# Two cross attentions rewritten with keys as score rows; in the first one a single fp32 product of probabilities and values

**Profiler page.** How to read it: one execution, slowest core, us unless ns; L and a number is a source line. 1 busy time by engine, 2 the same in 40 slices (tenths; PEclk the granted TensorE clock), 3 DMA queues, 4 the chain that set the end, 5 groups by cost and what they waited for, 6 DMA issues and landing times.

```text
span 1340.8 us, 20172 instructions
## 1 busy us (share of the span) xinstructions
PE 1258.1 (94%) x7600; PEld 1042.7 (78%) x7600; DVE 733.5 (55%) x1568; ACT 667.9 (50%) x1617; POOL 130.1 (10%) x114
## 2 busy tenths in 40 slices
PE   6999999999999897899999999999999877999996
PEld 4988888978978665588889788888978677778772
DVE  5465565446556254235644464456445467778782
ACT  4355454346546244225544453345345447778771
POOL 0000000000002000000000000000000004565560
PEclk9999999999999999999999999999999979999997
DMA  7011111031031546021010310111025266888820
GB/s 238 1 33 40 55 41 56 1 95 40 1 95 62 182 134 215 14 63 40 9 48 1 103 55 1 60 43 56 1 64 191 101 202 242 300 297 294 304 77 9
DMA packets 73772, 129.41 MB, mean 97 GB/s; under 512 B 6712, under 2 KB 19771, under 8 KB 73420
## 3 DMA queue, kind: packets, MB, share of 16 engines
q1 hardware_dynamic: 73676, 128.11, 28.9%
HBM read 127.77 MB, written 0.33 MB: 96 GB/s over the span
## 4 chain that ended last, share of the span: by engine, by line
PE 83%; DVE 7%; ACT 5%; issue 3%; DMA 1%; SPq 0%; POOL 0%; POOLq 0%; DVEq 0%; ACTq 0%
PE banks L479 15%; PE banks L480 14%; PE banks L481 14%; PE banks L690 8%; PE banks L1462 4%; PE banks L637 4%; PE banks L722 4%; PE banks L1522 3%; ACT prob L786 2%; PE banks L985 2%; PE banks L1502 2%; PE banks L1487 1%; PE banks L1488 1%; PE banks L715 1%; PE banks L1492 1%
## 5 line engine op out<-in xcount | busy, mean ns | idle before, releaser
L807 DVE TENSOR_TENSOR pt_lo<-banks,pt_hi 128x512 fp32r<-128x512 f32 (+1 forms) x272 | 182.4, 671 | 159.9 <-ACT pt_hi L794 159.8
L794 ACT ACTIVATE pt_hi<-banks 128x512 fp32r<-128x512 f32 (+1 forms) x272 | 159.6, 587 | 159.7 <-PE banks L690 158.0
L786 ACT ACTIVATE prob<-banks,stat 128x448 f32<-128x448 f32 (+1 forms) x288 | 185.4, 653 | 13.0 <-DVE stat L874 13.0
L868 DVE TENSOR_REDUCE stat<-banks 128x1 f32<-128x448 f32 (+1 forms) x288 | 175.7, 639 | 11.9 <-PE banks L481 11.8
L690 PE MATMUL banks<-const,prob 128*128 128x128 f32 x1056 | 160.8, 274 | 20.5 <-ACT prob L786 16.9
L479 PE MATMUL banks<-pt_hi,v_hi 128*128 128x256 f32 x528 | 174.1, 330 | 2.6 <-DVE heads L902 2.6
L690 PEld LDWEIGHTS banks<-const,prob 128*128 128x128 f32 x1056 | 128.2, 141 | 51.1 <-issue 26.2
L480 PE MATMUL banks<-pt_lo,v_hi 128*128 128x256 f32 x528 | 148.8, 282 | 0.0
L481 PE MATMUL banks<-pt_hi,v_lo 128*128 128x256 f32 x528 | 148.8, 282 | 0.0
L479 PE MATMUL banks<-k_hi,q_hi 128*128 128x448 f32 (+1 forms) x288 | 116.1, 403 | 2.5 <-ACT prob L786 2.5
L479 PE MATMUL banks<-wv_hi,ctx_hi 128*128 128x256 f32 x392 | 111.1, 283 | 2.2 <-DVE wv_lo L807 1.7
(11 more groups left out here) (268 smaller groups left out, 2356.1 us busy)
## 6 DMA issues: line engine op xcount, KB each, us to landing
s_w<-s_in SPq DMA_DIRECT2D x36, 1024.0 KB, 5.5
ring<-Wq SPq DMA_DIRECT2D x64, 256.0 KB, 3.4
ring<-Wo SPq DMA_DIRECT2D x64, 256.0 KB, 3.0
s_w<-s_out SPq DMA_DIRECT2D x16, 1024.0 KB, 5.5
m_wo<-m_wo SPq DMA_DIRECT2D x32, 256.0 KB, 3.0
s_acum<-acum_rows SPq DMA_DIRECT2D x16, 512.0 KB, 6.1
e_w<-e_w SPq DMA_DIRECT2D x6, 1024.0 KB, 9.6
prob<-ctxT SPq DMA_DIRECT2D x4, 896.0 KB, 10.1
```

The costliest lines, as they stand in the source:

```text
L786: nc.scalar.activation(prob[:, slot, o:o + w], banks[:, c, 0:w], ACT.Exp, bias=stat[:, slot, 10:11], accum_out=stat[:, slot, c:c + 1]).the ...
L794: nc.scalar.activation(pt_hi[:, n % 3, 0:w], bank[:, 0:w], ACT.Copy).then_inc(self.sem("p_hi"), 1)
L807: return nc.vector.tensor_tensor(out, in0, hi.bitcast(F32), ALU.subtract)
L868: nc.vector.tensor_reduce(stat[:, slot, 5 + c:6 + c], banks[:, c, 0:self.cuts[c]], AX.X, ALU.max).then_inc(self.sem("max_step"), 1)
```

**Old kernel.**

| what | value |
|---|---|
| median of three runs | 1344.51 us |
| profiled execution, its own time / its span | 1342.59 us / 1340.8 us |
| PE, DVE, ACT, POOL busy | 94%, 55%, 50%, 10% of the span |
| first cross attention | about 0 to 459 us |
| second cross attention | about 569 to 1068 us |
| PE, DVE, ACT, POOL busy in 250 to 350 us (layer 0) | 97.48, 53.64, 51.10, 0.00 us of 100 |
| PE, DVE, ACT, POOL busy in 800 to 900 us (layer 1) | 98.24, 47.18, 39.42, 0.00 us of 100 |
| granted TensorE clock in both stretches | 1.00 of full |

**Computes.**

```python
# x: [1, 128, 512], ctx: [1, 2048, 512]; 32 query heads of width 128
# layer 0: 4 key/value heads; its keys come from the context and the tokens (2176 keys, 17 tiles of 128)
# layer 1: 8 key/value heads, biases on all projections; 2048 keys, 16 tiles
q = (query @ Wq + bq).reshape(B, L, NKV, G, HDIM)
k_, v_ = jnp.split(kv @ Wkv + bkv, 2, axis=-1)
scores = jnp.einsum('blkgd,bmkd->bkglm', q, k) * scale
attn = jax.nn.softmax(scores, axis=-1)
o = jnp.einsum('bkglm,bmkd->blkgd', attn, v).reshape(B, L, NHEAD * HDIM)
x = x + (o @ Wo + bo)
...
x = x + attn0(ln(x));  x = x + ffn0(ln(x))
x = x + xattn1(ln(x), ctx)
x = x + attn1(ln(x));  x = x + ffn1(ln(x))
```

**Patch.** Four heads that share their keys form a group, eight groups a layer. The keys are now the weights and the queries of the group the moving side, so a score tile has 128 keys as rows and 4 x 128 query columns (S), and the exponentials go into the next product without being turned. ScalarE copies each score tile into one of 17 slots (KEEP); VectorE keeps a running maximum over tiles (MAX). At the end of a group the maximum is turned (TURN), reduced (NEG), spread over the partitions by a matmul (ROW), and VectorE adds its negative to each tile (SUB) before ScalarE's EXP. GpSimd, unused in these stages before, adds up the exponentials (SUM), and in layer 1 makes their low parts (LO); in the last group of layer 1 VectorE and TensorE do these two. A matmul with ones adds over partitions (END), a 512-wide reciprocal and a product finish the group (INV, OUT). In layer 0 values and probabilities are not split: one fp32 matmul per tile and group (PVW). In layer 1 the three passes stay, 512 wide. Queries are projected straight into columns (QA, QB), without a turn. The ring of weight tiles goes from 5 to 4.

```diff
-RING = 5
-LAG = 2
+RING = 4
+GROUPS = 8
+SLOTS = 17
+SCORE_BANKS = 3
+OUT_BANK, MAX_BANK, WORK_BANKS, SUM_BANK = 3, 4, (5, 6, 7), 0
+DELAY = 3
...
+    def boundary(g, h, leftover):
+
+        o = [("INV", g)] if g >= 0 else []
+        if h + 1 < GROUPS:
+            o += [("QA", h + 1)]
+        o += leftover + [("TURN", h)]
+        if h + 1 < GROUPS:
+            o += [("QB", h + 1)]
+        o += [("NEG", h)]
+        if g >= 0:
+            o += [("OUT", g)]
+        o += [("ROW", h), ("SUB", h, 0)]
...
+    for g in range(GROUPS):
+        h = g + 1
...
+        for i in range(tiles + DELAY):
+            k = i - DELAY
+            scored = ahead and 0 <= k < tiles
...
+            if scored:
+                plan += [("S", h, k)]
+            if 1 <= i <= tiles and not whole:
+                plan += [("HI", g, i - 1)]
+            if i < tiles:
+                plan += [("EXP", g, i)]
+            if scored:
+                plan += [("KEEP", h, k)]
+            if 1 <= i <= tiles and whole:
+                plan += [("SUM", g, i - 1)]
+            elif 1 <= i <= tiles:
+                plan += [("SUM", g, i - 1), ("LO", g, i - 1)] if ahead else [("LOV", g, i - 1)]
+            if i + 1 < tiles:
+                plan += [("SUB", g, i + 1)]
+            if scored:
+                plan += [("MAX", h, k)]
+            if 1 <= i <= tiles and whole:
+                plan += [("PVW", g, i - 1)]
+            if 2 <= i <= tiles + 1 and not whole:
+                plan += [("PV" if ahead else "PVS", g, i - 2)]
+            if i == tiles + 1 and (ahead or whole):
+                plan += [("END", g)]
+        if ahead:
+            plan += boundary(g, h, [(V, k) for k in values])
...
+                    elif kind == "PVW":
...
+                        pe.matmul(banks[:, OUT_BANK, :], v_whole[:, tile, kv * P:(kv + 1) * P], scores[:, u % SLOTS, :],
+                                  start=(tile == 0), stop=(tile == self.tiles - 1)).then_inc(self.sem("pv"), 1)
...
+                    elif kind == "INV":
...
+                        nc.vector.reciprocal(inv_row[:], banks[:, SUM_BANK, :] if on_pe else self.end_bank
+                                             ).then_inc(self.sem("e_inv"), 1)
...
+            def pool(self, pool):
+                def visit(e, t):
+                    if e[0] == "LO":
...
+                        nc.gpsimd.tensor_tensor(pt_lo[:, u % 3, :], scores[:, u % SLOTS, :],
+                                                pt_hi[:, u % 3, :].bitcast(F32), ALU.subtract
+                                                ).then_inc(self.sem("p_lo"), 1)
+                    elif e[0] == "SUM":
...
+                            pool.wait_ge(self.sem("sums"), t.at("sums"))
+                            ins = nc.gpsimd.tensor_tensor(total[:], total[:], s, ALU.add)
+                        ins.then_inc(self.sem("sums"), 1)
...
+            cross[0].pool(pool)
             mla_pool_weights(pool)
             ln_pool(pool, 1)
```

More of the change, by code:

```diff
@@ L76, in part @@
     return bass.ds(start, size)
-RING = 5
-LAG = 2
[L87 to L199, removed]
-        return o
[L203 to L207, removed]
@@ new lines, with attention_plan, first_scores @@
+RING = 4
[4 more added lines that the diff above has]
+DELAY = 3
+def attention_plan(layer, tiles, per_kv, per_pair):
+    chunks, value_steps = (tiles + 3) // 4, (tiles + 1) // 2
+    whole = layer == 0
+    V = "VW" if whole else "V"
+    def first_scores(c):
+        units = [(0, k) for k in range(4 * c, min(4 * c + 4, tiles))]
+        return [e for u in units for e in (("S", *u), ("KEEP", *u), ("MAX", *u))]
+    def boundary(g, h, leftover):
[9 more added lines that the diff above has]
+        o += [("ROW", h), ("SUB", h, 0)]
+        if h + 1 < GROUPS:
+            o += [("QCOL", h + 1)]
+        return o
+    plan, early_values = [], 0
+    if layer == 0:
+        plan += [("WK",), ("CTX", 0), ("WV",)]
+        for c in range(4):
+            plan += [("CTX", c)] if c else []
+            plan += [("K", c), (V, 2 * c), (V, 2 * c + 1)]
+            plan += [("QA", 0), ("QB", 0), ("QCOL", 0), ("QHI", 0), ("QLO", 0)] if c == 0 else []
+            plan += first_scores(c)
+        plan += [("K", 4), (V, 8)] + first_scores(4)
+        early_values = 9
+    else:
+        plan += [("WK",), ("WV",), ("K", 0), ("K", 1), (V, 0), ("QA", 0), ("QB", 0), ("QCOL", 0), ("QHI", 0),
+                 ("QLO", 0)]
+        for c in range(4):
+            plan += first_scores(c)
+            plan += [("K", c + 2)] if c < 2 else [("WK",)] if c == 2 else []
+            plan += [(V, c + 1)]
+        early_values = 5
+    plan += boundary(-1, 0, [])
+    for g in range(GROUPS):
+        h = g + 1
+        ahead = h < GROUPS
+        new_keys = ahead and h % per_kv == 0
+        new_values = ahead and h % per_pair == 0
+        values = list(range(value_steps)) if new_values else []
+        first_values = list(range(early_values, value_steps)) if g == 0 else []
+        for i in range(tiles + DELAY):
+            k = i - DELAY
+            scored = ahead and 0 <= k < tiles
+            if i == 1 and ahead:
+                plan += [("QHI", h), ("QLO", h)]
+            if i == 1 and new_values:
+                plan += [("WV",)]
+            if new_keys and i % 4 == 0 and i // 4 < chunks:
+                plan += [("K", i // 4)]
+            if first_values and i % 2 == 0 and first_values[0] <= i // 2 + 1:
+                plan += [(V, first_values.pop(0))]
+            if g and i == 2:
+                plan += [("WOA", g - 1, 0), ("WO", g - 1, 1)]
+            if g and i == 3:
+                plan += [("WO", g - 1, 2), ("WO", g - 1, 3), ("XADD",)]
+            if values and i >= 4 and i % 2 == 0:
+                plan += [(V, values.pop(0))]
+            if i == 14 and h + 1 < GROUPS and (h + 1) % per_kv == 0:
+                plan += [("WK",)]
+            if scored:
[22 more added lines that the diff above has]
+            plan += boundary(g, h, [(V, k) for k in values])
+        else:
+            plan += [("INV", g), ("OUT", g)] + [("WOA", g, 0)] + [("WO", g, j) for j in (1, 2, 3)] + [("XADD",)]
+    return plan
@@ L214 @@
     "WV": {"wv_hi": 2, "wv_lo": 2},
[L215 to L219, removed]
-    "S": {"s_full": 1},
-    "MAX": {"max_step": 1},
-    "NEG": {"neg_max": 1},
+    "QA": {"work": 1, "q_part": 1},
+    "QB": {"q_part": 1},
+    "QCOL": {"q_col": 1},
+    "QHI": {"q_hi": 1},
+    "QLO": {"q_lo": 1},
+    "K": {"work": 1, "k_full": 1, "k_hi": 1, "k_lo": 1},
+    "V": {"work": 1, "v_full": 1, "v_hi": 1, "v_lo": 1},
+    "VW": {"work": 1, "v_full": 1, "v_hi": 1},
+    "S": {"s_full": 1},
+    "KEEP": {"s_kept": 1},
+    "MAX": {"s_max": 1},
+    "TURN": {"work": 1, "m_turned": 1},
+    "NEG": {"m_neg": 1, "m_diag": 1},
+    "ROW": {"m_row": 1},
+    "SUB": {"subs": 1},
     "EXP": {"exps": 1},
-    "T": {"t_full": 1, "p_hi": 1, "p_lo": 1},
+    "HI": {"p_hi": 1},
+    "LO": {"p_lo": 1},
+    "LOV": {"p_lo": 1},
+    "SUM": {"sums": 1},
     "PV": {"pv": 1},
[L226 to L229, removed]
-}
-ITEMS = {"WK": 1, "WV": 2, "QMM": 4, "WO": 8}
-T_READ = {"QMM": "q_row", "QTR": "q_col", "V": "v_lo", "T": "p_lo", "NORM": "r_row", "WO": "x_sum"}
+    "PVS": {"pv": 1},
+    "PVW": {"pv": 1},
+    "END": {"work": 1, "e_full": 1},
+    "INV": {"e_inv": 1},
+    "OUT": {"scaled": 1},
+    "WOA": {"work": 1, "wo_part": 1},
+    "WO": {"wo_part": 1},
+    "XADD": {"x_sum": 1},
+}
+ITEMS = {"WK": 1, "WV": 2, "QA": 4, "WOA": 1, "WO": 1}
 STEPS = {
@@ L252 @@
 }
+for _k in range(8):
+    STEPS[f"slot_loads{_k}"] = [(f"m_wo_in{_k}", 64 if _k < 2 else 48), (f"s_w_in{_k}", 0)]
 SHARED = {}
@@ L303, in build @@
         xln = rows
+        diag = rows[:]
+        ones_r = place("ones_r", [P, P], F32R)
         shared = where[0]
@@ L312, in build @@
         v_lo = place("v_lo", [P, 17, 256], F32R)
+        v_whole = place("v_whole", [P, 17, 256], at=attn_base)
         k_base = where[0]
@@ L515, in __init__ @@
                 self.layer = layer
[L516 to L521 removed]
+                self.whole = layer == 0
+                self.tiles, self.per_kv, self.per_pair = ((17, 2, 4), (16, 1, 2))[layer]
+                self.plan = attention_plan(layer, self.tiles, self.per_kv, self.per_pair)
                 self.Wq, self.Wo = a[f"Wq{layer}"], a[f"Wo{layer}"]
@@ L547, in walk @@
             def walk(self, visit):
-                prologue, first, body, last = self.plan
                 tally = Tally(self.before)
-                for e in prologue + first + body * (self.turns - 2) + last:
+                for e in self.plan:
                     visit(e, tally)
@@ L555, in walk, with unit, work_bank, key_part @@
                     tally.add(e[0])
+            def unit(self, e):
+                return e[1] * self.tiles + e[2]
+            def work_bank(self, t):
+                return WORK_BANKS[t.local("work") % len(WORK_BANKS)]
+            def key_part(self, c):
```

(183 more changed lines are left out.)

335 lines of the change are left out of this document (102 added, 233 removed).

**Predicted.** TensorE, busy some 97% in the middle of both attentions, was taken as the bound. A queue 70 us shorter, less 60 given back, plus 20 from old stalls, made 30 us faster: 1316 us, range 1284 to 1356.

**Outcome.** The edit cost 7.7% of the run time.

The changed kernel takes 1448.33 us (median of four runs, 1447.85 to 1449.30), beside 1344.91 us for the kernel before (the three runs above and a fourth): a ratio of 1.077, 95% interval 1.075 to 1.079, slower by 103 us. The profiled execution has a span of 1447.4 us, against 1340.8, and a mean granted clock of 0.948, against 0.982.

The account below looks back on a forecast made before the run.

Parts of the forecast that it names:

- TensorE's queue: Both attentions: turns removed, score and value passes repriced, new sums and spreads added; the queue shrinks by about 70 us.
- ends of groups: At the 14 inner group boundaries, the chain from last scores to first value product gives back some 50 us.
- GpSimd in layer 1: Layer 1: 48 us of GpSimd operations a group beside 54 us of TensorE work; charged 10 us.
- the old order's own stalls: Both attentions: dropping the small stalls of the old interleaved order returns about 20 us.
- the single fp32 product of layer 0: Layer 0's values: 136 fp32 matmuls take 117 to 121 us against 98 for 816 passes, so 21 lost.
- the reciprocal of 3.35 us: Group ends: the 512-wide reciprocal on VectorE, ahead of NEG, was estimated at about 3.4 us.
- The stated way to a slower result: Layer 1: GpSimd, above 1.49 us an operation, paces and the chain adds, 65 us a group; about 1365 us.

**Why the prediction was wrong.**

The forecast was 30 us faster, to 1316 us; the kernel became 103 us slower. The main cause is that the change replaced a stream that kept TensorE nearly always busy with steps that wait in series for other engines: TensorE stood idle for 209.1 us, against 82.7 before, and after such waits its clock was often at half rate. Three edits take the whole loss away. A copy in place of the 512-wide reciprocal, which stands ahead of each new group's exponentials, took off 53.8 of 1448.3 us. Layer 1's low parts, needed in front of every value product, made on VectorE and not on GpSimd, took off 35.3, and layer 0's split of the context, put earlier, 21.4. Done together they took 110.8 us off, to 1337.6.

TensorE's largest new waits in the kernel after (who waited for whom: us in total, times, longest):

```profile
PE banks L473 <- POOL pt_lo L934: 68.1, 71, 5.1
PE banks L677 <- DVE rows L879: 23.1, 10, 3.8
PE banks L473 <- DVE ctx_lo L499: 20.8, 4, 6.1
PE banks L688 <- ACT scores L787: 11.1, 9, 1.4
PE banks L671 <- DVE inv_row L902: 10.1, 4, 2.9
PE banks L723 <- issue: 9.0, 2, 4.7
PE banks L713 <- POOL total L947: 7.0, 1, 7.0
PE banks L671 <- DVE top L868: 3.0, 2, 1.5
```

and its largest waits in the middle of the old attentions:

```profile
PE banks L690 <- ACT prob L786: 16.9, 30, 1.4
PE banks L479 <- DVE heads L902: 2.6, 4, 0.7
PE banks L479 <- ACT prob L786: 2.5, 9, 0.3
PE banks L690 <- DVE pt_lo L807: 2.2, 3, 0.7
```

Set against the forecast's terms, us (minus is faster):

| term | forecast | measured | from |
|---|---|---|---|
| TensorE's queue | -70 | -62 | busy time times mean granted clock: 1258.1 x 0.982, then 1238.3 x 0.948 |
| half clock | none | +42 | the rest of the busy time: 22.6, then 64.4 |
| ends of groups | +50 | +56 | waits on lines 677, 688, 671 (10.1 and 3.0) and 723 (9.0, in the last group of each layer) |
| GpSimd in layer 1 | +10 | +68 | wait for low parts |
| the old order's own stalls | -20 | -24 | waits on line 690 (16.9 and 2.2) and for `heads` and `prob` on line 479 (2.6 and 2.5), which are gone |
| prologue of layer 0 | none | +19 | wait for the split context, 1.4 before |
| other waits | none | +7 | one of 7.0 for GpSimd's sum, in layer 0's last group |

The first two rows are estimates from the pages; the measured column adds up to 106, the difference of the two spans. A wait is not yet what its removal gives, since another can stand behind it: with the low parts on VectorE the wait for them fell from 68.1 to 25.2 us and the time by 35.3.

Point by point:

- TensorE's queue was to shrink by about 70 us, and it shrank by about 62. A score pass of 512 columns takes 0.23 us at full clock, a whole fp32 value product 0.86. By these costs a group of layer 0 without new keys or values sums to about 36 us: scores 17 x 0.69, value products 17 x 0.86, queries 3.9, output 3.5, and 2.2 for sum, maximum and its turn. With a copy for the reciprocal such groups took 37.3 to 38.7 us.
- That the single fp32 product of layer 0 is no saving was right (136 x 0.86 = 117 us against an estimated 98). It is not the loss either: from the first value product on, layer 0 became 6 us shorter.
- The ends of groups were charged 50 us. The mechanism was right, the reciprocal of 3.35 us was as estimated, and TensorE's waits there, 56 us, are near the charge. What the step lacked is the clock. At 11 of 14 inner group ends it fell from 1.00 to 0.50 for several microseconds of load; with the copy it did so at 3. That is why the copy gave 53.8 us where the instructions lost 43: TensorE's idle time fell by 36 us and its busy time, for the same matmuls, by 19. Leaving out the maximum's turn and spread as well gave 13.9 more, less than the some 18 us of TensorE's own work that went with them. The Trainium skill, "TensorE: Matmul & The Clock Gate", Part 1, says that a gate sets TensorE's clock at full or half rate by how busy it has lately been; the records here agree, with 1.00 and 0.50 alone.
- GpSimd in layer 1 was charged 10 us, by setting 48 us of its work beside 54 us of TensorE's a group. This is the step that failed most: TensorE waited 68.1 us for GpSimd's low parts. An average over groups hides that half of them project new values and half do not. Without new values TensorE has about 43 us by the costs above (16 x 0.69 each for scores, value products and new keys, 9.6 for the rest) and GpSimd, which works nearly without a pause there, sets the pace: 61.1 us, and 53.6 when its sums were left out. With new values TensorE has about 66 (8 x 24 x 0.12 more), GpSimd has room, leaving the sums out changed nothing (79.3 and 79.4), and yet TensorE waits, because each value product needs a low part made just before it. Moving the low parts to VectorE took 18.7 us off the layer's three full middle groups without new values and 12.2 off the three with; nearly all the rest of the 35.3 lies ahead of them.
- In the groups with new values the trace also shows why GpSimd's room is of no use. ScalarE works in order and waits for new keys and values before it makes the next high part. ScalarE and GpSimd in the timeline of the changed kernel, a group with new values:

```profile
877.27 0.69 ACT L764 ACTIVATE k_hi<-banks,bias_k 128x512 fp32r<-128x512 f32 x1 [2.84 <-PE banks L475]
...
880.15 0.60 ACT L773 ACTIVATE v_hi<-banks 128x512 fp32r<-128x512 f32 x1 [2.18 <-PE banks L475]
880.64 0.62 ACT L793 ACTIVATE pt_hi<-scores 128x512 fp32r<-128x512 f32 x1
...
881.34 1.29 POOL L934 TENSOR_TENSOR pt_lo<-scores,pt_hi 128x512 fp32r<-128x512 f32 x1 [6.45 <-ACT pt_hi L793]
```

  GpSimd is idle for 6.45 us behind a high part that stands behind two evictions. No run moved these apart, so what this order costs is not shown.
- "Dropping the old weave's own small stalls returns about 20 us" held: waits of about 24 us are gone. What it left out is that the new order has stalls of its own in place of them. In layer 0's middle TensorE was idle for 14 of 376 us and is now for 27 of 364, in layer 1's for 11 of 447 and now for 85 of 486.
- The prologue of layer 0 was not priced at all. The plan puts each block's split behind the score copies of the block before, on the same ScalarE and VectorE; TensorE waited 20.8 us for it, and the first value product came at 102.5 us and not 66.8.
- The stated way to a slower result, GpSimd pacing layer 1 with the chain added to it at 65 us a group and 1365 us in all, was near the measured groups (61.1 and 79.3, 70 on average), but it held neither the clock nor the prologue.

So the forecast failed in three terms: GpSimd in layer 1 (68 us of waits against 10), half clock (about 42 against none) and the prologue (19 against none). What stays open is the rest of layer 1: with all three edits in place its six full middle groups still exceed the 43 and 66 us of TensorE's costs by about 40 us. TensorE still waits 19.1 us for low parts from the layer's first value product on; ScalarE's order is the suspect, and it was not tested.

**What to carry to other kernels.**

When a bound engine's queue is shortened, price next what each step of the new order waits for, group kind by group kind: an average over unlike groups hides both the pacing engine and the bare latency. A long instruction on the only path between two groups can cost its gap and then a spell of half clock, as it did at 11 of 14 group ends here, so move it off that path or cover it fully. Read a changed start-up as its own stage; work split late on an in-order engine waits behind everything that stands before it.

**What the runs showed of the hardware.**

- Replacing 16 reciprocals of 3.35 us by copies of 0.68 gained 53.8 us, 11 more than the instructions lost, as the granted clock rose from 0.948 to 0.963. A 512-wide reciprocal takes five times as long as a copy of the same size. The Trainium skill, "VectorE: DVE Perf Modes", section "First, the fixed hardware budget", says that the reciprocal runs as an iterative divide, repeated; it gives no time, and the fivefold one here fits.
- GpSimd's 128x512 operations took 1.28 to 1.30 us here, 1.49 in the later stage of the same kernel. With the low parts on VectorE, whose operation reads two SBUF tiles, GpSimd's additions in layer 1 rose from 1.30 to 1.51 us on average, while those in layer 0 stayed at 1.28 to 1.29. VectorE's low part took 0.78 us beside them, against 0.69 in the layer's last group, where GpSimd adds nothing. The Trainium skill, "SBUF — State Buffer", section "SBUF: two separate sides", says that such a VectorE operation and one of GpSimd that reads SBUF exclude each other at a shared port pair; both lengthened here, which fits.
